# A binary convolution and gated state-space block: convolution results packed in 32 bits, parameter loads, waits and small operations moved

### What is the reference?

```python
# layer 0: x1 = x + binary depthwise 3x3 convolution of the signs of the normalised x
x = x + conv3x3_depthwise(sign(group_norm(x)), sign(kernel))
# layer 1, on v = group_norm(x):
avg, mx = mean(v, (1, 2)), max(v, (1, 2))          # per image and channel
gate = sigmoid(fc(avg) + fc(mx))                   # fc: 256 -> 16 -> 256 with relu
xc = v * gate
feat = [mean(xc, channels), max(xc, channels)]     # per pixel
y = state_space_scan(feat[0]);  s = conv7x7(feat)
x2 = xc * sigmoid(y) + xc * sigmoid(s)
out = x + relu(batch_norm(x2))                     # batch statistics over all images
```

### Which lines change?

The convolution's result goes into a 32-bit integer (ScalarE multiplies by 257 and adds a lifted bias), in which the upper and the lower half's values stand as whole bytes, the lower one scaled by 4 like the lower half of x; VectorE reads both bytes in place and no longer rounds. Loads of x are issued ahead of those of the parameters; 42 small parameter loads go from SyncE to GpSimd; GpSimd fills only the left and right columns of the sign tile. The transposition and the copy of the maxima of image i - 2, and the first product of the channel gate, change places in the streams, as does the gate's argument on VectorE. Small operations on the statistics are merged, one of them on ScalarE. In the last image, two loads of the spatial convolution are issued earlier.

```diff
-        packed, low_p = ([scratch[:, (2 * k + b) * TP:(2 * k + b + 1) * TP] for b in range(2)] for k in range(2))
-        packed = [t.bitcast(i16) for t in packed]
-        top_p = [t.bitcast(i8).rearrange("p (n o) -> p n o", o=2)[:, :, 0] for t in packed]
+        packed = [scratch[:, 2 * b * TP:2 * (b + 1) * TP].bitcast(i32) for b in range(2)]
+        conv_p = [[t.bitcast(i8).rearrange("p (n o) -> p n o", o=4)[:, :, 2 * part] for part in range(2)] for t in packed]
...
# SyncE
-                for dst, src in ((kraw, conv_k_d), (w1, w1_d), (w2, w2_d), (gammas, gamma_d), (betas, beta_d)):
-                    sp.dma_start(dst[:], src).then_inc(params_in, 16)
                 for p in range(3):
                     load_x(0, p)
+                for dst, src in ((kraw, conv_k_d), (w1, w1_d), (w2, w2_d), (gammas, gamma_d), (betas, beta_d)):
+                    sp.dma_start(dst[:], src).then_inc(params_in, 16)
...
-                for src, col in ((A_d[0, :], 0), (B_w_d[:, 0], 1), (B_b_d, 2), (C_w_d[:, 0], 3), (C_b_d, 4)):
-                    for i in range(GI):
-                        sp.dma_start(scol[i:P:GI, col:col + 1], ...)      # and two more; now on pool, after its constants
...
-                    if h == 2:
+                    if h == 0:
                         sp.wait_ge(turned, NB * NTILE)
...
+                        sp.dma_start(bands_flat, bands_d).then_inc(bands_in, 16)
+                        sp.wait_ge(pads_made, 2)
+                        load_features(sp, 0)
# GpSimd
-                steps(nc.gpsimd.memset(signs_raw[:, :], HALF))
+                steps(nc.gpsimd.memset(signs[:, :, :, 0:WP:WP - 1], HALF))
# ScalarE
                     nc.scalar.activation(packed[k % 2].rearrange("p (b n) -> p b n", b=2),
-                                         banks(turn[k % 2], HB), ACT.Identity, bias=border[:, j:j + 1]
-                                         ).then_inc(unpack_in, 1)
+                                         banks(turn[k % 2], HB), ACT.Identity, bias=border[:, j:j + 1], scale=SPREAD
+                                         ).then_inc(conv_packed, 1)
...
+                    nc.scalar.activation(par_of(i)[:, 0:NJ], small_ps(i)[:, 1000:1000 + NJ], ACT.Identity,
+                                         scale=-1.0 / GS).then_inc(shift_made, 1)
...
+                        if h == 5 and i >= 2:
+                            max_rows(i - 2)
+                        pack(i, h, first)
                         if h == 1 and channels:
                             hidden(i - 1)
-                        pack(i, h, first)
-                        if h == 5 and i >= 2:
-                            max_rows(i - 2)
# VectorE
-                    dve.wait_ge(unpack_in, i * (NU * NJ) + k + 1)
-                    nc.vector.tensor_scalar(low_p[b], packed[b], ROUND, ROUND, ALU.add, ALU.subtract
-                                            ).then_inc(unpack_steps, 1)
-                    for part, conv in ((0, top_p[b]), (1, low_p[b])):
-                        if part:
-                            hold(dve, unpack_steps, base + 1)
+                    dve.wait_ge(conv_packed, i * (NU * NJ) + k + 1)
+                    for part, conv in enumerate(conv_p[b]):
...
-        ST0, ST1, ST2, ST3, ST5, ST6 = 2, 1, 5, 8, 1, 6      # small steps on the statistics of an image
+        ST0, ST1, ST2, ST3, ST5, ST6 = 2, 1, 4, 5, 1, 4
...
+                        if h == 1 and channels:
+                            gate_argument(i - 1)
                         if u + 2 < NU:
                             make_signs(i, u + 2, j)
-                        if h == 1 and channels:
-                            gate_argument(i - 1)
# TensorE
                                 if t == 2 and h == 0 and channels:
                                     stat_sums(i - 1)
-                                if t == 2 and h == 1 and channels:
-                                    hidden(i - 1)
                                 ins = tap(1, t)
                         else:
                             for t in range(9):
+                                if t == 5 and h == 5 and i >= 2:
+                                    max_rows(i - 2)
...
                         ins.then_inc(convolved, 1)
-                        if h == 5 and i >= 2:
-                            max_rows(i - 2)
+                        if h == 1 and channels:
+                            hidden(i - 1)
```

More of the change, by code:

```diff
@@ L33, in binary_conv_then_gated_ssm_block @@
     fp16 = mybir.dt.float16
-    i16 = mybir.dt.int16
+    i32 = mybir.dt.int32
     i8 = mybir.dt.int8
@@ L57, in binary_conv_then_gated_ssm_block @@
     HALF = (PACK + 1) / 2
+    XL = 4.0
+    SPREAD, LIFT = 257.0, 32768.0
+    assert XL * 2 ** 16 == PACK * (SPREAD - 1)
     ROUND = 1.5 * 2 ** 23 * PACK
@@ L142, in binary_conv_then_gated_ssm_block @@
         xsum_2 = sb("xsum_2", [P, 2, NJ])
-        mean64 = sb("mean64", [P, NJ])
+        mean_low = sb("mean_low", [P, NJ])
         x1max_p = sb("x1max_p", [P, NJ, 2 * NS])
@@ L147, in binary_conv_then_gated_ssm_block @@
         mean0 = sb("mean0", [P, 2, NJ])
-        nmean0 = sb("nmean0", [P, 2, NJ])
         st = sb("st", [P, 16, NJ])
@@ L152, in binary_conv_then_gated_ssm_block @@
         hid = sb("hid", [NRED, 1])
-        cur2 = sb("cur", [P, 2, 2, NJ])
-        cur = [cur2[:, b, :, :] for b in range(2)]
         gbias = sb("gbias", [P, 2, NJ])
@@ L207, in __call__ @@
                 self.eng.wait_ge(self.done, self.base + self.n)
[L209 to L214, removed]
         scol = sb("scol", [P, 6])
@@ L239, in binary_conv_then_gated_ssm_block @@
         signs_made = sem("signs_made")
-        unpack_in = sem("unpack_in")
-        unpack_steps = sem("unpack_steps")
+        conv_packed = sem("conv_packed")
         edges_made = sem("edges_made")
@@ L254, in binary_conv_then_gated_ssm_block @@
         rstd_made = sem("rstd_made")
+        shift_made = sem("shift_made")
         fc_in_made = sem("fc_in_made")
@@ L468, in halves_of, with par_of, gate_scale @@
             return [(q, min(q + 512, w)) for q in range(0, w, 512)]
+        def par_of(i):
+            return par[:, (i + 1) % NB, :]
+        def gate_scale(i, j):
+            return par_of(i)[:, NJ + j:NJ + j + 1]
         def small_ps(i):
@@ L661, in max_out @@
                                  ).then_inc(feats_out, 16)
+                for p in range(3):
+                    load_x(0, p)
                 for dst, src in ((kraw, conv_k_d), (w1, w1_d), (w2, w2_d), (gammas, gamma_d), (betas, beta_d)):
                     sp.dma_start(dst[:], src).then_inc(params_in, 16)
-                for p in range(3):
-                    load_x(0, p)
                 sp.dma_start(lsa[:, :], lsa_d.broadcast_to([H, KS * KS * 2])).then_inc(lsa_in, 16)
@@ L687, in first_group @@
                             sp.wait_ge(sum_out[b], 16 * GI * turns(b, 2, NS) + 1)
+                        sp.dma_start(bands_flat, bands_d).then_inc(bands_in, 16)
+                        sp.wait_ge(pads_made, 2)
+                        load_features(sp, 0)
+                    if h == 2:
                         for j in range(NJ):
@@ L691, in first_group @@
                         load_m(sp, 0, px[0][0])
[L692 to L695, removed]
                     if h == 11:
@@ L786, in _ @@
                                               base=PAD, pattern=[[-1, H + KS - 1]], channel_multiplier=1))
+                for src, col in ((A_d[0, :], 0), (B_w_d[:, 0], 1), (B_b_d, 2), (C_w_d[:, 0], 3), (C_b_d, 4)):
+                    for i in range(GI):
+                        pool.dma_start(scol[i:P:GI, col:col + 1],
+                                     src.rearrange("(n o) -> n o", o=1)).then_inc(p2_params, 16)
+                for src, col in ((d_w_d[0, :], 0), (d_b_d, 1)):
+                    pool.dma_start(dcol[:, col:col + 1],
+                                 src.rearrange("(n o) -> n o", o=1).broadcast_to([P, 1])).then_inc(p2_params, 16)
                 pool.wait_ge(turned, NB * NTILE)
@@ L810, in evacuate @@
                     src = (turned_ps(n) if i else first_ring[n % 3])[:, 0:TP].rearrange("c (t p) -> c p t", t=TG)
-                    nc.scalar.activation(dst, src, ACT.Identity, scale=PACK if part else 1.0,
+                    nc.scalar.activation(dst, src, ACT.Identity, scale=XL if part else 1.0,
                                          accum_out=xsum_p[:, j, 2 * u + part:2 * u + part + 1]).then_inc(evacuated, 1)
@@ L827, in square @@
                     nc.scalar.activation(squares.rearrange("p (a n) -> p a n", a=2), unit(i, j, u),
-                                         ACT.Square, bias=nmean0[:, i % 2, j:j + 1],
+                                         ACT.Square, scale=-1.0, bias=mean0[:, i % 2, j:j + 1],
                                          accum_out=x1sq_p[:, j, u:u + 1]).then_inc(squared, 1)
@@ L856, in apply_gate @@
```

(64 more changed lines are left out.)

### What did one profiled run look like?

One profiled execution on the slowest core, in us unless ns is written; L12 is line 12 of the kernel. 1 busy time (PEld: TensorE's weight loads), 2 busy tenths in 40 slices (PEclk: granted clock), 3 DMA queues, 4 the chain that ended last, 5 costly groups with the idle time before them and its releaser, 6 DMA issues. The chain is left out here.

```text
span 3401.3 us, 51228 instructions
## 1 busy us (share of the span) xinstructions
PE 2570.0 (76%) x17105; PEld 1644.3 (48%) x17105; DVE 3071.3 (90%) x4403; ACT 2692.8 (79%) x3748; POOL 47.4 (1%) x69
## 2 busy tenths in 40 slices
PE   5899999999999999999887533333476766667676
PEld 4556555665556555565443100000255555555555
DVE  8789989999999999999987899999999998999997
ACT  4788888888888888888766588888788888888888
POOL 1000000000000000000000300000000000000000
PEclk8999999999999999999998655555688787887877
DMA  6899888988889888998766599999599999999997
GB/s 237 315 400 361 349 346 350 407 344 352 347 358 396 350 348 347 362 393 347 290 214 165 171 419 421 421 422 421 225 425 429 430 422 423 421 423 422 418 423 326
DMA packets 199284, 1228.01 MB, mean 361 GB/s; under 512 B 30016, under 2 KB 39160, under 8 KB 157868
## 3 DMA queue, kind: packets, MB, share of 16 engines
q1 hardware_dynamic: 197452, 1223.42, 89.9%
q0 software_dynamic: 1632, 1.99, 0.2%
HBM read 805.14 MB, written 420.17 MB: 360 GB/s over the span
## 5 line engine op out<-in xcount | busy, mean ns | idle before, releaser
L1404 PE MATMUL psum<-signs,taps 128*128 128x448 f16 x4032 | 877.4, 363 | 51.1 <-DVE signs L1037 43.8
L1508 PE MATMUL psum<-signs,picked 12*128 12x448 bf16 x896 | 326.4, 507 | 338.8 <-DMA signs<-gate_scratch 269.6
L1404 PEld LDWEIGHTS psum<-signs,taps 128*128 128x128 f16 x4032 | 395.3, 100 | 382.4 <-DVE signs L1037 50.9
L1899 ACT ACTIVATE stage<-psum 128x512 f32<-128x512 f32 x784 | 406.4, 613 | 166.3 <-DMA out_dram<-stage 145.7
L1919 DVE SCALAR_TENSOR_TENSOR xc<-xt,curs,psum 128x1792 f32<-128x1792 f32 x222 | 452.0, 2078 | 78.3 <-PE psum L1508 75.0
L811 ACT ACTIVATE xt<-psum 128x896 f32<-128x896 f32 x416 | 377.8, 912 | 146.1 <-PE psum L1306 145.9
L1711 DVE SCALAR_TENSOR_TENSOR xc<-xt,curs,psum 128x1792 f32<-128x1792 f32 x224 | 455.6, 2077 | 32.4 <-PE psum L1508 31.5
L1645 ACT ACTIVATE xc<-xc 128x1792 f32<-128x1792 f32 x224 | 380.1, 1697 | 94.0 <-DVE xc L1711 94.0
L1306 PE MATMUL psum<-ident,stage 128*128 128x128 f32 x3136 | 412.7, 275 | 54.5 <-DMA stage<-x_dram 38.3
L1089 DVE CUSTOM_DVE_ANT_0 xt<-scratch,xt 128x896 f32<-128x896 int8 (+1 forms) x416 | 436.0, 1085 | 0.0
L1887 ACT ACTIVATE xc<-xc,bn,curs 128x1792 f32<-128x1792 f32 x224 | 411.4, 1901 | 7.4 <-DVE xc L1919 4.2
(11 more groups left out here) (217 smaller groups left out, 2907.7 us busy)
## 6 DMA issues: line engine op xcount, KB each, us to landing
xt<-x_scratch SPq DMA_DIRECT2D x210, 1792.0 KB
stage<-x_dram SPq DMA_DIRECT2D x224, 896.0 KB, 9.3
out_dram<-stage SPq DMA_DIRECT2D x112, 1792.0 KB, 13.5
xc<-x_scratch SPq DMA_DIRECT2D x210, 896.0 KB, 8.5
x_scratch<-xt SPq DMA_DIRECT2D x208, 896.0 KB, 7.7
x_scratch<-last_unit SPq DMA_DIRECT2D x16, 896.0 KB, 7.2
signs<-ssm_scratch SPq DMA_DIRECT2D x14, 448.0 KB, 4.7
xc<-ssm_scratch SPq DMA_DIRECT2D x14, 448.0 KB, 4.8
```

The costliest lines, as they stand in the source:

```text
L1404: return nc.tensor.matmul(turn[h % 2][:, b * 512:b * 512 + HB], taps[:, j, t, :], signs[:, j, r:r + RT // 2, dw:dw + W], start=t == 0, sto ...
L1508: last = nc.tensor.matmul(dst[:, b, :], picked[:, b * P:(b + 1) * P], gate_rows[:, s * BW:(s + 1) * BW], start=True, stop=True)
L1899: nc.scalar.activation(outs[n % 2][:, 2 * k:2 * k + 2, :].rearrange("p t c -> p (t c)"), out_ps[k % 4], ACT.Identity).then_inc(staged, 1)
```

### How long did it take before?

| | |
|---|---|
| median of three runs | 3406.57 us (3403.17 to 3411.41) |
| profiled execution, its own time | 3403.08 us |
| its span in the profile | 3401.3 us |
| TensorE, VectorE, ScalarE busy, whole span | 76%, 90%, 79% |
| the same from 800 to 1000 us, of 200 us | 186.5, 184.0, 170.0 us; granted clock 0.98; DMA share 0.95, 375 GB/s |
| the same from 2000 to 2200 us | 75.0, 186.0, 162.9 us; granted clock 0.50; DMA share 1.01, 421 GB/s |
| GpSimd's fill of the whole sign tile (line 775) | 11.12 us, from 5.50 us on |
| VectorE's first sum over x of image 0 (line 1003) | starts at 50.61 us |

### Faster or slower?

The edit saved 1.6% of the run time.

The changed kernel takes 3351.34 us (median of four runs, 3349.41 to 3357.47) against 3408.99 us (3403.17 to 3412.24) for the kernel before, run again beside it. The ratio is 0.9836, with a 95% interval of 0.9816 to 0.9856; the two medians alone give 0.9831. The profiled spans differ by 51.2 us, 3350.1 against 3401.3.

The account below looks back on a forecast made before the run. It took gapless TensorE to bound the image stage, so only its waits counted: 45 us over fifteen images, 4 us in the last, 6 us at the start, 55 us in all. It predicted 3352 us, 3320 to 3384 us 8 times in 10.

Parts of the forecast that it names:

- TensorE, not VectorE, sets the pace of a strip: Image stage: TensorE works 6.78 us without a gap between a strip's transposes and the next, so only its waits count.
- Three waits worth 2.46 us an image: Image stage, TensorE: waits of 1.06 us (copy of maxima), 0.68 us (gate's first product), 0.72 us (gate's argument) should go.
- VectorE's saving counts nowhere but in the last image: Image stage: removed rounding and folded steps, about 5.5 us an image on VectorE, credited only where no next image is transposed.
- shorter chains: Between images: shorter chains of dependent steps were expected to give 0.4 to 0.6 us an image.
- The start gains 6 us: Before the first image's mean: faster taps without the long fill, less parameters landing some 5 us later, leave 6 us.
- The taps: Start, VectorE: 18 taps that took 16.85 us beside GpSimd's 11.12 us fill, estimated at 5 us without it.
- 45 us over fifteen images: Image stage, all images but the last: 3 us each from removed TensorE waits and shortened work between images.
- the same 3 us to every image: Image stage: expected gain per image from the three TensorE waits plus 0.4 to 0.6 us, applied to fifteen images.
- The last image gains 4 us by VectorE: Last image: with no next image to transpose, VectorE's saving counts there, 4 us.
- the sum of 55 us: Whole kernel: total expected gain, 45 us over fifteen images, 4 us in the last and 6 us at the start.

### Why was the prediction right in its sum and wrong in several of its steps?

The main cause of the measured gain: in images 2 to 14 TensorE waits less between its strips. Each of these images is 2.61 us shorter (107.60 to 104.99), together 33.9 of the 51.2 us between the two profiled spans. TensorE's idle time in them fell from 101.0 to 72.4 us, which is 28.6 of the 33.9 us; its busy time fell from 1297.8 to 1292.5 us, and no run shows why. Another 13.0 us come from the start and image 0: with the 42 small parameter loads put back on SyncE all of them are lost, and with GpSimd's long fill put back 4.3 of them. 5.2 us come from the last image.

**TensorE, not VectorE, sets the pace of a strip: right.** The prediction counted TensorE's 6.78 us between the transposes of two strips as the floor. After the change it is still 6.78 us, though VectorE has 0.3 us less to do in each strip. With the 16-bit packing and its rounding put back alone, the thirteen images grew by 0.98 us each, not by the 3.9 us that VectorE then is busy longer.

**Three waits worth 2.46 us an image (for the copy of the maxima, the gate's first product and the gate's argument) vanish by moving these steps in the instruction streams: the size was wrong.** The waits did vanish. But with the moves alone undone an image took 1.17 us more, not 2.46 us: the waits for the gate's inputs and argument (the inputs are what the first product waits for) came back as 0.36 and 0.42 us in place of 0.68 and 0.72 us, since VectorE was earlier there in any case, and the changed order had brought a new wait of 0.65 us for VectorE's reduction and 0.33 us more for its maxima.

**VectorE's saving counts nowhere but in the last image: wrong.** The prediction left it out where TensorE sets the pace. With both packing and order as before, an image took 106.62 us in place of 107.60: 0.98 us are left for the merged small operations, which no run put back by themselves. In that run TensorE's wait for the gate's inputs was 3.7 in place of 11.1 us over thirteen images, and the one for x 8.6 in place of 13.4 us. The packing adds 0.46 us in the old order and 0.98 us in the changed one. TensorE's transposition of the maxima shows why: with 16-bit packing it waits in its new place 1.51 us for VectorE's reduction, more than the 1.06 us that it lost in the old place; with the 32-bit packing 0.65 us. So VectorE, which does not set the pace, decides how long the waits of TensorE are. The prediction had put 0.4 to 0.6 us down to shorter chains; measured along one path, 0.98 (merged operations) + 0.46 (packing) + 1.17 (moves) = 2.61 us.

**The start gains 6 us: too much, and the step that makes it count was missed.** The mean of image 0 came 3.66 us earlier. The taps took 5.76 us as estimated (5 us), but the parameters came 6.4 us later instead of 5, and in the end VectorE waited for data (0.78 us for ScalarE). The fill's part is shown: with it put back the mean came 4.91 us later, and one VectorE operation of 0.22 us took 5.55 us, to the end of the fill (11.12 us). But in the kernel before, the early images were held by something else. SyncE was busy with 42 small loads until 64 us, TensorE waited 7.84 us for the first x of image 1, and image 0 ended at 140.51 us. With the loads alone put back on SyncE it ended at 140.60 us, although its start stayed early: all 13.0 us of start and image 0 were gone, and the kernel took 3364.05 us. Packing and order have no part in this: with either put back, image 0 took 78.7 and 78.6 us (79.45 in the changed kernel, 88.78 before). The prediction read the start up to the first mean only and never asked what SyncE did next.

**45 us over fifteen images: the sum was met, not the parts.** It was 9.33 (image 0, by the loads) + 0.17 (image 1) + 33.9 = 43.4 us. The forecast gave the same 3 us to every image, but the code computes the gate of an image during the next one and copies its maxima during the one after that, so image 0 had none of the three waits and image 1 only two (0.9 and 2.0 us). Image 1 gained 0.17 us in the profile although these two went, since TensorE then waited 3.51 us for the last data of the next x, where it had not waited before. With the long fill put back, nothing else changed, image 1 took 100.05 us in place of 102.51; the wait was 2.20 us there, and the products behind it ran at a granted clock of 1.00 instead of 0.66. First the changed kernel, then that run:

```profile
224.66 2.10 PE L1301 MATMUL psum<-ident,stage 128*128 128x128 f32 x14 [3.51 <-DMA stage<-x_dram]
226.55 1.70 PE L1348 MATMUL psum<-ident,stage 128*128 128x128 f32 x7
```

```profile
227.47 1.75 PE L1301 MATMUL psum<-ident,stage 128*128 128x128 f32 x14 [2.20 <-DMA stage<-x_dram]
229.05 0.93 PE L1348 MATMUL psum<-ident,stage 128*128 128x128 f32 x7
```

Image 1 took 100.1 to 100.9 us in four of the five experiments, so the changed kernel's own profile shows less gain there than most.

**The last image gains 4 us by VectorE: right.** It was 5.2 us. Putting the 16-bit packing back cost 2.75 us there in the changed order and 4.41 us in the old one (131.40 to 135.81 us). With packing and order both put back the last image took 135.81 us against 136.73 us before, so all that was left in, its two earlier loads and the merged operations, is worth 0.9 us at most beside them.

So the sum of 55 us stands against 51.2 us between the profiles and 57.7 us between the medians, because the waits forecast too large (17 us too much for the moves over the thirteen images) met gains that the prediction had not counted: the merged operations, the packing, and SyncE's queue. That these cancelled is luck. What comes after the first scan differs by up to 9 us between the profiled runs of these kernels (1621.5 to 1630.5 us) with no code changed there, so a difference of whole times below that size says nothing by itself.

### What carries over to other kernels?

Where two engines are both nearly full, count the waits of the one that has no gap in its inner loop, but do not leave out the work of the other: here each wait was as long as the other engine was late, and a moved instruction may only wait for somebody else. Before crediting an earlier start, follow every queue past it: what an engine that issues transfers has to issue next can hold the gain back entirely. And test parts both alone and together, since removing two causes of a wait can be worth more than the sum of both: here packing and moves gave 0.46 and 0.64 us an image each alone, and 1.63 us together.

### What did the runs show of the hardware that was not expected?

With a single GpSimd fill of 11.12 us running, a VectorE operation on 128 x 18 numbers (0.22 us alone) took 5.55 us, to the end of the fill (16.59 and 16.57 us); the operations behind it took their usual times. A small load cost SyncE about 0.63 us of issue (eight in 5.0 us) and GpSimd about 0.48 us (eight in 3.8 us), so the 42 of them kept SyncE busy for 27 us. Reading one byte out of four from a 32-bit tile cost VectorE no more than reading one out of two (1083 and 1084 ns), and ScalarE stored 32-bit integers as fast as 16-bit ones (1001 and 999 ns).
